# A relational graph kernel: the inverse degrees of the first gather as three bfloat16 parts on 48 rows

## The edit

The inverse degrees (16 types by 6,400 nodes, float32) are split into three bfloat16 parts, whose sum is the float32 value, by five more operations of VectorE on 80x1280; 15 DMAs instead of five lay them on 48 partitions in the space of the old table, and the pool clears only its first 16 rows as before. The edge types of a group are broadcast to 48 partitions instead of 16, the one-hot matrix is made in bfloat16 on 48 partitions, each compared with its number modulo 16, and `weigh` multiplies 48x128 bfloat16 by 48x128 bfloat16.

```diff
+        self.part3 = sb("d_part3", [CUTS * k.R, 3, self.n], BF16)
...
-        sp.wait_ge(self.s_one, 2)
-        for c in range(CUTS):
-            sp.dma_start(k.degT[:, c * self.n:(c + 1) * self.n], self.inv[c * k.R:(c + 1) * k.R]).then_inc(self.s_back, 16)
+        sp.wait_ge(self.s_one, 7)
+        for i in range(3):
+            for c in range(CUTS):
+                sp.dma_start(k.thirds[i * k.R:(i + 1) * k.R, c * self.n:(c + 1) * self.n],
+                             self.part3[c * k.R:(c + 1) * k.R, i]).then_inc(self.s_back, 16)
...
         one(v.reciprocal(self.inv[:], self.inv[:]))
+        one(v.tensor_copy(self.part3[:, 0], self.inv[:]))
+        one(v.tensor_tensor(self.inv[:], self.inv[:], self.part3[:, 0], ALU.subtract))
+        one(v.tensor_copy(self.part3[:, 1], self.inv[:]))
+        one(v.tensor_tensor(self.inv[:], self.inv[:], self.part3[:, 1], ALU.subtract))
+        one(v.tensor_copy(self.part3[:, 2], self.inv[:]))
...
-        typ = sb("a_typ", [k.R, 2, EG], I32)
-        hotT = sb("a_hotT", [k.R, 2, EG])
+        typ = sb("a_typ", [3 * k.R, 2, EG], I32)
+        hotT = sb("a_hotT", [3 * k.R, 2, EG], BF16)
...
-                        sp.dma_start(typ[:, g % 2], k.typ[g * EG:(g + 1) * EG].partition_broadcast(k.R)).then_inc(s_t[g % 2], 16)
+                        sp.dma_start(typ[:, g % 2], k.typ[g * EG:(g + 1) * EG].partition_broadcast(3 * k.R)).then_inc(s_t[g % 2], 16)
...
                             mm = pe.matmul(psw[:, u, j * P:(j + 1) * P], hotT[:, u, j * P:(j + 1) * P],
-                                           k.degT[:, bass.ds(at, WIN)], start=True, stop=True)
+                                           k.thirds[:, bass.ds(at, WIN)], start=True, stop=True)
...
-                        v.tensor_scalar(hotT[:, u], typ[:, u], k.part[0:k.R, 0:1], None, ALU.is_equal).then_inc(s_th, 1)
+                        v.tensor_scalar(hotT[:, u], typ[:, u], k.part_r[0:3 * k.R, 0:1], None, ALU.is_equal).then_inc(s_th, 1)
...
-                    k.degT = first.enter_context(nc.sbuf_tensor("k_degT", [k.R, k.NP], F32))
+                    deg3 = first.enter_context(nc.sbuf_tensor("k_degT", [3 * k.R, k.NP], F32))
+                    k.degT, k.thirds = deg3[0:k.R, :], deg3[:].bitcast(BF16)[:, 0:k.NP]
```

More of the change, by code:

```diff
@@ L463, in gather_sp @@
         sp.wait_ge(self.s_go, 16 * CUTS)
-        sp.wait_ge(self.s_one, 2)
-        for c in range(CUTS):
-            sp.dma_start(k.degT[:, c * self.n:(c + 1) * self.n], self.inv[c * k.R:(c + 1) * k.R]).then_inc(self.s_back, 16)
+        sp.wait_ge(self.s_one, 7)
[3 more added lines that the diff above has]
+                             self.part3[c * k.R:(c + 1) * k.R, i]).then_inc(self.s_back, 16)
     def wait_sp(self, sp):
-        sp.wait_ge(self.s_back, 16 * CUTS)
+        sp.wait_ge(self.s_back, 3 * 16 * CUTS)
         sp.wait_ge(self.s_c, 2)
+        sp.wait_ge(self.s_sel, 7)
     def select_dve(self, v):
@@ L481, in select_dve @@
                                     op0=ALU.is_ge, op1=ALU.mult))
+        link(v.tensor_scalar(self.sel[:, 0, 0:1], k.part[:], float(k.R), float(-k.R), ALU.is_ge, ALU.mult))
+        link(v.tensor_tensor(k.part_r[:], k.part[:], self.sel[:, 0, 0:1], ALU.add))
+        link(v.tensor_scalar(self.sel[:, 0, 0:1], k.part[:], float(2 * k.R), float(-k.R), ALU.is_ge, ALU.mult))
+        link(v.tensor_tensor(k.part_r[:], k.part_r[:], self.sel[:, 0, 0:1], ALU.add))
     def inverse_dve(self, v):
@@ L728, in ended @@
             run(False)
-        for_windows(k, "deg", deg.window, ended, lambda: run(True), fresh=k.degT[:])
+        for_windows(k, "deg", deg.window, ended, lambda: run(True), fresh=k.degT)
 def stage_first(k, x, W0_b, gate_w, gate_b, table, rows_of):
@@ L811, in _ @@
                             rest(k, sp, s_th, g + 1)
-                            sp.dma_start(typ[:, u], k.typ[bass.ds(g * EG, EG)].partition_broadcast(k.R)).then_inc(s_t[u], 16)
+                            sp.dma_start(typ[:, u], k.typ[bass.ds(g * EG, EG)].partition_broadcast(3 * k.R)).then_inc(s_t[u], 16)
                 @block.vector
@@ L2321, in gnn_moe_gcn_lstm @@
         k.iota_i, k.part_i = sb("iota_i", [P, P], I32), sb("part_i", [P, 1], I32)
-        k.iota, k.part = sb("iota", [P, P]), sb("part", [P, 1])
+        k.iota, k.part, k.part_r = sb("iota", [P, P]), sb("part", [P, 1]), sb("part_r", [P, 1])
         k.ones, k.zero, k.ident, k.upper, k.strict = (sb(n, [P, P]) for n in ("ones", "zero", "ident", "upper", "strict"))
```

## The program it belongs to

```python
def _L0_gnn_ref(x, W_r, W0_w, W0_b, edge_index, edge_type, num_nodes_local):
    src = edge_index[0]
    dst = edge_index[1]
    deg = jnp.zeros((R, N), dtype=x.dtype).at[edge_type, dst].add(1.0)
    deg = jnp.maximum(deg, 1.0)
    h_all = jnp.einsum('nd,rdo->rno', x, W_r)
    msg = h_all[edge_type, src] / deg[edge_type, dst][:, None]
    agg = jax.ops.segment_sum(msg, dst, num_segments=N)
    return agg + x @ W0_w.T + W0_b

x = x + _L0_gnn_ref(_layernorm(x, axis=-1), ..., edge_index, edge_type_16, 6250)
x = x + _L0_ffn_ref(...)   # eight experts, top 1
x = x + _L1_gnn_ref(...)   # a second gather over the same edges, without types
x = x + _L1_ffn_ref(...)   # an LSTM
```

## Baseline

| what | value |
|---|---|
| time, median of three runs | 4497.06 us (4492.99 to 4503.1) |
| time of the profiled execution | 4462.34 us |
| its span in the trace | 4460.6 us |
| TensorE matmul busy | 3620.2 us, 81% |
| VectorE busy | 1892.6 us, 42% |
| GpSimd busy | 1689.3 us, 38% |
| mean granted TensorE clock | 0.856 |
| first load of the first gather issued | 799.1 us after the span's start |
| last load of the first gather issued | 1985.0 us after the span's start |

### One profiled run, no edit

The page is one execution under the profiler, slowest core; times in us unless marked ns, Lnnn a source line. Parts: engine busy times, 40 slices in busy tenths (PEclk is TensorE's granted clock), DMA queues, the critical chain, the costliest instruction groups (busy, mean ns, idle before and its releaser), DMA issues. The chain is left out here.

```text
span 4460.6 us, 61216 instructions
## 1 busy us (share of the span) xinstructions
PE 3620.2 (81%) x19537; PEld 2807.0 (63%) x19537; DVE 1892.6 (42%) x5872; ACT 913.0 (20%) x2407; POOL 1689.3 (38%) x1769
## 2 busy tenths in 40 slices
PE   7999999577888877877999644566766778999996
PEld 3444444576777767765666444454555557999996
DVE  4555300233344444553555421223344445444687
ACT  2333333000000111112333200000000002444554
POOL 1000000566666666652222366766666660000000
PEclk9999999667767777788999866777788899999998
DMA  4333444333344444443333323334344544433333
GB/s 148 150 152 152 158 169 162 105 94 101 111 116 124 131 127 132 144 131 120 114 115 114 105 84 92 112 113 123 123 139 143 157 153 146 154 126 119 109 109 112
DMA packets 240339, 567.38 MB, mean 127 GB/s; under 512 B 44899, under 2 KB 130428, under 8 KB 226191
## 3 DMA queue, kind: packets, MB, share of 16 engines
q1 hardware_dynamic: 150912, 319.30, 20.7%
q0 software_dynamic: 85344, 238.92, 18.0%
q10 hardware_dynamic: 3760, 5.24, 0.3%
HBM read 371.44 MB, written 191.42 MB: 126 GB/s over the span
## 5 line engine op out<-in xcount | busy, mean ns | idle before, releaser
L918 POOL DMA_INDIRECT a_msg<-scratch_hrel,k_rel_row x782 | 758.1, 969 | 432.8 <-issue 213.3
L1642 POOL DMA_INDIRECT b_msg<-scratch_gx,k_src_row x782 | 770.6, 985 | 388.6 <-issue 228.1
L992 PE MATMUL a_ps<-a_hit,a_msg 128*128 128x128 f32 x3128 | 580.2, 352 | 151.3 <-issue 103.0
L704 PE MATMUL r_psm<-k_w,r_xnT 128*128 128x512 f32 x1568 | 693.2, 597 | 4.9 <-ACT r_hst L668 4.0
L1693 PE MATMUL b_ps<-b_hit,b_msg 128*128 128x128 f32 x3128 | 482.7, 315 | 214.0 <-issue 112.5
L992 PEld LDWEIGHTS a_ps<-a_hit,a_msg 128*128 128x128 f32 x3128 | 520.5, 255 | 202.1 <-issue 137.7
L1693 PEld LDWEIGHTS b_ps<-b_hit,b_msg 128*128 128x128 f32 x3128 | 460.3, 228 | 267.3 <-issue 154.0
L2096 PE MATMUL l_psg<-k_hall,k_whhT 128*128 128x125 f32 x4640 | 550.5, 277 | 5.2 <-DVE k_hall L2222 5.2
L2096 PEld LDWEIGHTS l_psg<-k_hall,k_whhT 128*128 128x128 f32 x4640 | 538.1, 193 | 5.7 <-DVE k_hall L2222 5.7
L704 PEld LDWEIGHTS r_psm<-k_w,r_xnT 128*128 128x128 f32 x1568 | 293.0, 191 | 348.6 <-issue 340.6
L1797 DVE TENSOR_TENSOR k_accT<-k_accT,b_ps 128x256 f32 x196 | 82.5, 421 | 636.6 <-DMA a_typ<-scratch_typ 445.3
(11 more groups left out here) (276 smaller groups left out, 3692.8 us busy)
## 6 DMA issues: line engine op xcount, KB each, us to landing
scratch_hrel<-r_hst SPq DMA_DIRECT2D x98, 1024.0 KB
l_xr<-scratch_xrow SPq DMA_DIRECT2D x146, 512.0 KB, 3.4
scratch_xrow<-n_xs SPq DMA_DIRECT2D x50, 512.0 KB
a_msg<-scratch_hrel,k_rel_row POOLq DMA_INDIRECT x782
b_msg<-scratch_gx,k_src_row POOLq DMA_INDIRECT x782
n_xb<-scratch_gx SPq DMA_DIRECT2D x48, 256.0 KB
scratch_xtab<-g_xn SPq DMA_DIRECT2D x49, 132.0 KB
scratch_x<-n_xo SPq DMA_DIRECT2D x50, 128.0 KB
```

The costliest lines, as they stand in the source:

```text
L704: mm = pe.matmul(psm[:, c % 4], xnT[:, u, kk], k.w[:, kk, c * 512:(c + 1) * 512], start=(kk == 0), stop=(kk == 1))
L918: pool.indirect_dma_start(msg[:, q, j], None, table, bass.IndirectOffsetOnAxis(ap=rows_of[:, g, j:j + 1].bitcast(U32), axis=0)).then_inc(s ...
L992: mm = pe.matmul(ps[:, u, kk, 0:WIN], msg[:, g % SL, j, kk * P:(kk + 1) * P], hit[:, u, j], start=(j == 0), stop=(j == pieces(g)[-1]))
L1642: pool.indirect_dma_start(msg[:, q, j], None, rows_of, bass.IndirectOffsetOnAxis(ap=k.src_row[:, g, j:j + 1].bitcast(U32), axis=0)).then_i ...
```

## Measured

The edit hardly moved the run time (-0.35%).

| | kernel before | kernel after |
|---|---|---|
| median (runs) | 4500.69 us (6: 4492.99 to 4506.38) | 4485.49 us (6: 4478.60 to 4489.64) |
| ratio, 95% interval | | 0.9965 (0.9952 to 0.9979) |
| time of the profiled execution | 4462.34 us | 4489.64 us |

The change gains 15 us.

A forecast was written before the change was run, and what follows sets the result against it. The prediction took TensorE at its lower clock, 5.85 us a group against 5.0 us for GpSimd's loads, to bound the first gather. 4497 us less 50 us there, with the split hidden, gave 4447 us, range 4375 to 4492 us.

The forecast's parts named there:

- Step 1: First gather: a group's weights on TensorE go from 2.07 to 0.5 us, busy time from 291.7 to about 70 us.
- Step 2: First gather: TensorE's 5.85 us a group falls to 4.3, under GpSimd's 5.0, so the limit moves to the loads.
- Step 3: First gather: of at most 210 us of waits, about 50 us come back, at the second gather's 69 loads in 100 us.
- Step 4: Split of the inverse degrees: about 7 us more of VectorE, hidden because TensorE is the limit there.
- The way to the other side: Both gathers: landing holds them, 64 KB more types a group delay it some 3%, 4530 us; slower by over 0.2%: 0.11.
- the lower clock: First gather: a lower granted clock may give back some of the sums' time; no size given.

## Review

### Why the prediction was wrong

It gave 4447 us, 50 us faster; the kernel became 15 us faster (ratio 0.9965, interval 0.9952 to 0.9979). The direction was right and the size was not: by the traces the first gather gave about 20 us, and the split of the inverse degrees took about 6 us of it back.

**The main cause.** The first gather isn't paced by TensorE's work. GpSimd's indirect loads and TensorE hold each other up: while loads follow each other without pause, TensorE's products come slowly; the late sums keep the message buffers full, so GpSimd has to stop; in the stop TensorE catches up. Shown by taking the coupling away: with loads that wait for no sums, TensorE finished 16 groups in 900 us beside them and 169 in the 600 us after they had ended. With no loads it needs 3.6 us a group, with as many bytes in plain loads from SyncE 3.8 us, and with the indirect loads 6.2 us before the change and 6.1 after it. A lower clock can't make this difference: the sixteen records of a group's sums took 2.05 us at the higher clock and 3.78 us at the lower, less than a factor of 2, and 56 us a group beside uncoupled loads is a factor of 15. A TensorE with less to do mostly idles more in that loop: of the 196 us that the weights lost, 159 came back as its idle time around the weights and the sums.

**Step 1, the weights shrink.** The prediction made 0.5 us of the 2.07 us of a group's weights, and about 70 us of the 291.7 us of busy time. Measured: 0.60 us and 95.4 us. The step held; the busy time came out a third over the estimate.

**Step 2, TensorE at its lower clock falls behind GpSimd, and the limit then moves to the loads' 1.25 us.** This failed. TensorE falls behind because its products come slowly beside the loads, not because a group has 5.85 us of work for it (weights 2.07, sums 3.78) against 5.0 us for GpSimd's four loads. With the sums cut to one pass, TensorE was busy 406 us in 1000 instead of 640, and GpSimd still issued only 664 loads in that time, not 800; the kernel took 0.9927 of the time before.

**Step 3, of the 210 us of waits only about 50 come back, as the second gather has no weights and issues 69 loads in 100 us.** This is the mis-sized term of the sum: 50 us forecast (58 by its own figures, as 782 loads at 69 in 100 us take 1133 of 1191 us), about 20 measured. The prediction took 69 for the pace that the first gather would reach once its weights were short. The loads reached 65 in 100 us (651 in 1000), and the additions went from 160 or 162 to 163 in 1000 us. Even with the weights left out the kernel took 0.9929 of the time before, 31 us less in all; so all of the weight work together, 292 us of TensorE, is worth 31 us here with the split paid, and the change took about half of it. The doubt behind the step, that something beside TensorE's load holds the second gather, fits what the first gather showed, but no kernel here changed the second.

**Step 4, the split hides.** It didn't. The five operations add 5.4 us to VectorE, behind a reciprocal of 8.1 us. VectorE does the layer norm of the next tile of nodes only after them; ScalarE waits for that layer norm 14.91 us (9.44 us in the kernel before), and behind it in ScalarE's order stand the four copies that empty TensorE's products. So TensorE waits 9.49 us. The timeline of the kernel after:

```profile
496.29 8.15 DVE L496 RECIPROCAL d_inv<-d_inv 80x1280 f32<-80x1280 f32 x1
...
504.47 0.82 DVE L497 CAST d_part<-d_inv 80x1280 bf16<-80x1280 f32 x1
505.33 1.49 DVE L498 TENSOR_TENSOR d_inv<-d_inv,d_part 80x1280 f32<-80x1280 f32 x1
...
510.38 0.43 DVE L103 BATCH_NORM_STATS2 ln_stats<-k_xt 128x6 f32<-128x256 f32 x1 [0.33 <-DVE d_part L501]
...
511.18 0.29 ACT L112 ACTIVATE ln_rstd<-ln_mv,k_eps 128x1 f32<-128x1 f32 x1 [14.91 <-DVE ln_mv L104]
511.38 2.02 ACT L681 COPY r_hst<-r_psm 128x512 f32<-128x512 f32 x4
...
512.00 3.78 PE L717 MATMUL r_psm<-k_w,r_xnT 128*128 128x512 f32 x4 [9.49 <-ACT r_hst L681]
```

The page of the kernel before has the same wait for ScalarE at 4.0 us:

```profile
L704 PE MATMUL r_psm<-k_w,r_xnT 128*128 128x512 f32 x1568 | 693.2, 597 | 4.9 <-ACT r_hst L668 4.0
```

The difference, 5.5 us, lies on TensorE's path in a stage where TensorE is busy nearly all the time. The split was not run by itself, but every kernel with it shows the 9.5 us, and its first load of the first gather starts between 802.9 and 806.2 us; without it the first load starts at 797.7 us in the kernel before (the 799.1 us given there is its second load) and at 796.9 us with only the types on 48 rows. Without that loss of about 6 us, the kernel would have gained about 20 us of the 50.

**The way to the other side,** that 64 KB more of types for each group delay the loads by 3%, did not come: with the types on 48 rows as the only change, the kernel took 0.9995 of the time before (0.9986 to 1.0005). Nor did the lower clock take much: the granted clock of the gather was 0.74 before and 0.73 after.

### What to carry to other kernels

When two engines wait for each other through a ring of buffers, their idle and busy times do not tell which one sets the pace: take the coupling away, so that each side runs its own pace beside the other, and count finished groups. Here the stage sped up little when TensorE's busy time went from about 800 us in 1000 to 406 (31 us), and much when half of the loads went (442 us): look for the cause on the side whose removal helps. Before cutting work next to indirect loads from GpSimd, measure the same work with plain loads or none.

### What the runs showed of the hardware

Indirect loads issued by GpSimd without pause slowed TensorE's products, which do not touch the loaded buffers: 56 us a group beside them (900 us for 16 groups, with 97 GB/s moving) against 3.6 without loads and 3.8 beside plain loads from SyncE with 219 GB/s. The weight loads and products then came one by one, 1.4 us apart. With half of the loads, in shorter runs with pauses (52 in 100 us), a group took 3.8 us. How the one reaches the other inside the chip no run here shows.

The Trainium skill (SBUF — State Buffer, section "SBUF: two separate sides") says that DMAs and compute engines use separate ports, so that neither can slow the other. The plain loads agree, at 3.8 us a group against 3.6; beside the indirect loads TensorE was some fifteen times slower, and the measurement decides for this kernel. Whether the two meet in the SBUF no run here shows.
